# In the second attention, VectorE sums the expert rows of two batches instead of one, and TensorE takes two subtractions over from VectorE

## The edit

GpSimd no longer sums batch 1 and starts with batch 2, once both batches of the preamble are normalised (`xn_ready` 4). VectorE sums batch 1 in the preamble, after it has normalised batch 0. `rest` goes away: a bfloat16 matrix `minus`, the negated identity, is made once by ScalarE, and TensorE adds minus times the high part, later minus times the middle part, onto the bank that still holds the projection. ScalarE casts the middle and the low part straight from that bank. The first matmul of the projection alone clears the bank's flags, and `turn` waits until the low part is taken.

```diff
     def gpsimd(self, pool):
-        for m in range(1, BATCH):
+        pool.wait_ge(self.xn_ready, 4)
+        for m in range(2, BATCH):
             pool.wait_ge(self.rows_in[m % 2], 32 * (m // 2 + 1))
-            self.sum(pool, self.nc.gpsimd, m % 2, self.summed, ADDS * (m - 1), lambda: wait(pool, self.xn_ready, 2 * m - 2))
+            self.sum(pool, self.nc.gpsimd, m % 2, self.summed, ADDS * (m - 2), lambda: wait(pool, self.xn_ready, 2 * m - 2))
...
-    def take_rest(self, dve, i, u):
-        dve.wait_ge(self.high, 2 * i + u + 1)
-        self.nc.vector.tensor_tensor(self.rest[:], self.ps, self.parts[:, u, 0, :], ALU.subtract).then_inc(self.rested, 1)
-
-    def take_low(self, dve, i, u):
-        dve.wait_ge(self.middle, 2 * i + u + 1)
-        self.nc.vector.tensor_tensor(self.parts[:, u, 2, :], self.rest[:], self.parts[:, u, 1, :], ALU.subtract).then_inc(self.split, 1)
-
     def vector_first(self, dve):
-        dve.wait_ge(self.rows_in[0], 32)
-        self.sum(dve, self.nc.vector, 0, self.first_summed, 0, lambda: None)
         for u in range(2):
+            dve.wait_ge(self.rows_in[u], 32)
+            self.sum(dve, self.nc.vector, u, self.first_summed, ADDS * u, lambda: None)
             self.add_to_x(dve, 0, u)
             self.statistics(dve, 0, u)
             for part in range(4):
                 self.root(dve, part)
-            if u == 1:
-                self.take_rest(dve, 0, 0)
-                self.take_low(dve, 0, 0)
             self.normalise(dve, 0, u)
-        self.take_rest(dve, 0, 1)
-        self.take_low(dve, 0, 1)
...
     def turn(self, pe, i, u):
         pe.wait_ge(self.xn_ready, 4 * i + 2 * u + 2)
-        wait(pe, self.rested, 2 * i + u)
+        wait(pe, self.split, 2 * i + u)
...
+    def take_away(self, pe, i, u, part):
+        pe.wait_ge(self.high if part == 0 else self.middle, 2 * i + u + 1)
+        pe.matmul(self.ps, self.minus[:], self.parts[:, u, part, :], start=False, stop=True,
+                  skip_group_check=True).then_inc(self.rested if part == 0 else self.rested_again, 1)
...
     def tensor(self, pe, st, s):
+        if b and s in (5, 7):
+            self.take_away(pe, *b, (s - 5) // 2)
...
     def take_middle(self, act, i, u):
         act.wait_ge(self.rested, 2 * i + u + 1)
-        self.nc.scalar.copy(self.parts[:, u, 1, :], self.rest[:]).then_inc(self.middle, 1)
+        self.nc.scalar.copy(self.parts[:, u, 1, :], self.ps).then_inc(self.middle, 1)
+
+    def take_low(self, act, i, u):
+        act.wait_ge(self.rested_again, 2 * i + u + 1)
+        self.nc.scalar.copy(self.parts[:, u, 2, :], self.ps).then_inc(self.split, 1)
...
     def scalar(self, act, st, s):
+        if b and s == 7:
+            self.take_low(act, *b)
```

More of the change, by code:

```diff
@@ L1463, in open @@
         self.xn_t = sb("xn_t", [P, DC, SEQ], F32)
-        self.rest = sb("rest", [P, DC * SEQ], F32)
+        self.minus = sb("minus", [P, P], BF16)
         self.parts = sb("parts", [P, 2, 3, DC * SEQ], BF16)
@@ L1472, in open @@
         self.high, self.rested, self.middle, self.split = sem("high"), sem("rested"), sem("middle"), sem("split")
+        self.rested_again, self.negated = sem("rested_again"), sem("negated")
         self.written = [sem("written0"), sem("written1")]
@@ L1483, in load_rows @@
         if j == 0 and not (isinstance(i, int) and i == 0):
-            if isinstance(i, int) and (i, u) == (1, 0):
-                sp.wait_ge(self.first_summed, ADDS)
+            if isinstance(i, int) and i == 1:
+                sp.wait_ge(self.first_summed, ADDS * (u + 1))
             else:
-                sp.wait_ge(self.summed, ADDS * (2 * i + u - 2))
+                sp.wait_ge(self.summed, ADDS * (2 * i + u - 3))
         load_expert_rows(sp, self.k, 4 * i + 2 * u + j, u, j)
@@ L1538, in add_to_x @@
         dve.sem_clear(self.own)
-        if isinstance(i, int) and (i, u) == (0, 0):
-            dve.wait_ge(self.first_summed, ADDS)
+        if isinstance(i, int) and i == 0:
+            dve.wait_ge(self.first_summed, ADDS * (u + 1))
         else:
-            dve.wait_ge(self.summed, ADDS * (2 * i + u))
+            dve.wait_ge(self.summed, ADDS * (2 * i + u - 1))
         x2 = self.k.x[:, bass.ds(4 * i + 2 * u, 2), :]
@@ L1607, in vector @@
                 self.normalise(dve, *b)
[L1608 to L1611, removed]
     def vector_last(self, dve, divided):
@@ L1630, in project @@
             last = pe.matmul(self.ps[:, m * SEQ:(m + 1) * SEQ], self.wq[:, c, m, :], self.xn_t[:, c, :],
-                             start=(c == 0), stop=(c == DC - 1))
+                             start=(m == c == 0), stop=(c == DC - 1), skip_group_check=True)
         last.then_inc(self.q_ready, 1)
+    def take_away(self, pe, i, u, part):
+        pe.wait_ge(self.high if part == 0 else self.middle, 2 * i + u + 1)
+        pe.matmul(self.ps, self.minus[:], self.parts[:, u, part, :], start=False, stop=True,
+                  skip_group_check=True).then_inc(self.rested if part == 0 else self.rested_again, 1)
     def tensor_first(self, pe):
@@ L1639, in tensor_first @@
             self.project(pe, 0, u, 1)
+            if u == 0:
+                pe.wait_ge(self.negated, 1)
+            for part in range(2):
+                self.take_away(pe, 0, u, part)
     def tensor(self, pe, st, s):
@@ L1664, in take_middle @@
         act.wait_ge(self.rested, 2 * i + u + 1)
-        self.nc.scalar.copy(self.parts[:, u, 1, :], self.rest[:]).then_inc(self.middle, 1)
+        self.nc.scalar.copy(self.parts[:, u, 1, :], self.ps).then_inc(self.middle, 1)
+    def take_low(self, act, i, u):
+        act.wait_ge(self.rested_again, 2 * i + u + 1)
+        self.nc.scalar.copy(self.parts[:, u, 2, :], self.ps).then_inc(self.split, 1)
     def scalar_first(self, act):
+        self.nc.scalar.activation(self.minus[:], self.k.ident_b[:], ACT.Copy, scale=-1.0).then_inc(self.negated, 1)
         for u in range(2):
@@ L1671, in scalar_first @@
             self.take_middle(act, 0, u)
+            self.take_low(act, 0, u)
     def scalar(self, act, st, s):
```

## The computation

```python
x = x + _L0_ffn_ref(_layernorm(x, axis=-1), ...)      # 8 experts a token, weighed and summed
x = x + _L1_xattn_ref(_layernorm(x, axis=-1), ctx_1024, Wq, Wk, Wv, Wo)

q = (x_q @ Wq.T).reshape(Bq, Tq, 16, 16).transpose(0, 2, 1, 3)
scores = jnp.einsum('bhqd,bhkd->bhqk', q, k) / jnp.sqrt(16)
scores = jnp.where(causal, -jnp.inf, scores)
attn = jax.nn.softmax(scores, axis=-1)
```

## The kernel as it stood

| | |
|---|---|
| time, median of 3 runs | 1137.54 us (1134.96 to 1138.79) |
| the profiled execution, its own time | 1142.81 us |
| its span | 1140.9 us |
| second attention with its preamble | from about 741 to 958 us of the span |
| busy over the whole span | PE 83%, DVE 54%, POOL 47%, ACT 32% |

### Its profile

One profiled execution on the slowest core, in us unless ns is written; L12 is line 12 of the kernel. 1 busy time (PEld: TensorE's weight loads), 2 busy tenths in 40 slices (PEclk: granted clock), 3 DMA queues, 4 the chain that ended last, 5 costly groups with the idle time before them and its releaser, 6 DMA issues. The chain is left out here.

```text
span 1140.9 us, 21554 instructions
## 1 busy us (share of the span) xinstructions
PE 941.4 (83%) x5670; PEld 635.6 (56%) x5670; DVE 616.9 (54%) x1818; ACT 361.7 (32%) x884; POOL 535.8 (47%) x514
## 2 busy tenths in 40 slices
PE   1178788869199999999999999606788896799999
PEld 1135445447167777777777777404666674465665
DVE  6568998777144444444444444385887761333220
ACT  3526555443122222222222222111454563112211
POOL 4400676766567777777777777350524100111010
PEclk9999977798699999999999999855899997699999
DMA  6564443104466566656666776246777432000000
GB/s 217 173 163 134 98 95 89 40 25 134 134 200 208 184 215 193 216 176 197 218 213 218 220 218 197 88 198 199 210 203 200 110 82 91 0 14 5 19 19 19
DMA packets 78863, 160.69 MB, mean 141 GB/s; under 512 B 18448, under 2 KB 44048, under 8 KB 76480
## 3 DMA queue, kind: packets, MB, share of 16 engines
q1 hardware_dynamic: 59264, 112.23, 33.3%
q0 software_dynamic: 19520, 47.41, 13.3%
HBM read 118.09 MB, written 41.22 MB: 140 GB/s over the span
## 5 line engine op out<-in xcount | busy, mean ns | idle before, releaser
L1306 PE MATMUL ex_ps<-ex_w_gu,ex_rows_t 128*128 x640 | 260.7, 489 | 0.5 <-ACT ex_rows_t L1373 0.5
L1273 POOL DMA_INDIRECT expert_outs<-ex_result,slot_places x160 | 157.4, 984 | 69.0 <-DVE ex_result L1419 58.0
L1268 POOL DMA_INDIRECT ex_rows<-moe_rows,slot_tokens x160 | 153.9, 962 | 54.2 <-issue 48.8
L886 POOL DMA_INDIRECT expert_lists<-rt_number,rt_idx x128 | 124.2, 970 | 110.4 <-DVE rt_idx L993 67.8
L1325 PE MATMUL ex_ps<-ex_w_down,ex_hidden_t 96*128 x640 | 166.6, 382 | 1.0 <-DVE ex_hidden_t L1411 1.0
L621 ACT ACTIVATE a_probs<-a_ps 128x512 f32<-128x512 f32 (+1 forms) x256 | 133.3, 540 | 103.4 <-PE a_ps L483 53.7
L466 PE MATMUL a_ps<-stacked_keys,a_qst 96*128 96x256 bf16 (+1 forms) x512 | 113.2, 295 | 55.0 <-DMA stacked_keys<-k_stack 24.0
L1379 ACT ACTIVATE ex_act_g<-ex_ps 128x192 f32<-128x192 f32 x160 | 52.8, 330 | 320.2 <-PE ex_ps L1306 320.2
L1419 DVE TENSOR_SCALAR ex_result<-ex_ps,ex_rows 128x256 f32<-128x256 f32 x160 | 77.4, 484 | 93.6 <-PE ex_ps L1325 93.6
L1306 PEld LDWEIGHTS ex_ps<-ex_w_gu,ex_rows_t 128*128 128x128 f32 x640 | 109.8, 192 | 9.9 <-issue 1.8
L1325 PEld LDWEIGHTS ex_ps<-ex_w_down,ex_hidden_t 96*128 96x128 f32 x640 | 108.1, 188 | 12.2 <-issue 2.3
(11 more groups left out here) (221 smaller groups left out, 1417.9 us busy)
## 6 DMA issues: line engine op xcount, KB each, us to landing
ex_w_gu<-in_w_gu_dram SPq DMA_DIRECT2D x64, 384.0 KB, 3.5
gathered<-expert_outs SPq DMA_DIRECT2D x16, 1024.0 KB, 5.7
ex_w_down<-in_w_down_dram SPq DMA_DIRECT2D x64, 192.0 KB, 4.0
a_qst<-q_stack SPq DMA_DIRECT2D x32, 192.0 KB, 3.9
stacked_keys<-k_stack SPq DMA_DIRECT2D x32, 192.0 KB, 3.9
a_qst<-q_stack SPq DMA_DIRECT2D x32, 128.0 KB, 3.7
stacked_keys<-k_stack SPq DMA_DIRECT2D x32, 128.0 KB, 3.7
k_stack<-split_parts SPq DMA_DIRECT2D x8, 384.0 KB, 2.6
```

The lines of the kernel that those rows point to most:

```text
L886: nc.gpsimd.indirect_dma_start(k.lists, bass.IndirectOffsetOnAxis(ap=self.idx[:, t, s:s + 1], axis=0), self.number[:, t, s:s + 1], None).t ...
L1268: nc.gpsimd.indirect_dma_start(rows[:, t % R, :], None, k.xn.rearrange("t p d -> (t p) d"), bass.IndirectOffsetOnAxis(ap=k.ids[:, begin + ...
L1273: nc.gpsimd.indirect_dma_start(k.outs, bass.IndirectOffsetOnAxis(ap=k.places[:, begin + t:begin + t + 1], axis=0), result[:, t % R], None) ...
L1306: last = pe.matmul(ps[:, 2 + j % 2, 0:2 * FF], rows_t[:, j % 2, c * P:(c + 1) * P], w_gu[:, bass.ds(ring, 1), c, :].rearrange("p a n -> p ...
```

## On the chip

Change in run time: -1.5%.

The changed kernel takes 1117.95 us (1116.77 to 1124.01) where the kernel before, on the same chip, takes 1136.25 (1132.01 to 1138.79). The ratio is 0.9846, with a 95% interval of 0.9807 to 0.9884; by it the change takes 17.5 us off, and 13 to 22 are the ends. The forecast of 1120.0 was right, and the time lies in its range.

What follows compares the result with a forecast made beforehand. No engine is full; GpSimd's sums hold VectorE up in the preamble, and GpSimd's round paces the attention. Preamble -12.0 and attention -5.5 make -17.5, from 1137.5 to 1120.0 us, range 1116 to 1124.

Steps and rivals of the forecast that it cites:

- GpSimd silent in the preamble: Preamble: batch 0's root on VectorE takes 2.34 + 0.04 instead of 14.79 us, so `xn` comes 12.4 earlier.
- Batch 1's sum on VectorE: Preamble: VectorE needs 4.42 us for it, hidden while batch 0 is in TensorE and ScalarE and its bank is taken.
- The split: Preamble, batch 0's parts: 2.54 us instead of 2.10, 0.4 more, with take-aways at 0.602; no more than before at 0.384.
- The sum of -12.0: Whole preamble: 12.4 us gained on the root less 0.4 for the split.
- The attention, -5.5: Attention: four GpSimd rounds gain 4.4 us, the last sum 0.6, the last odd step about 0.5.
- 1.1 was taken: Attention: gain in us per GpSimd round, the middle of 0.6 to 1.6.
- the 0.6: Attention: the even step's first reduction comes 1.6 instead of 2.24 us after GpSimd's second add, 0.6 gained a round.
- the 0.5: Attention: further gain in us per round if the maxima are turned sooner after the even step's first reduction.
- The rival that the stall only moves: Attention: GpSimd's adds hold the cut instead of `take_low`, rounds stay 20.5, attention brings 0.5; 1125.0 us, chance 0.23.
- The rival that more comes through: Attention: rows land sooner, TensorE keeps up, half of 18.6 us, 9.3, goes; 1116.0 or less, chance 0.10.
- TensorE standing still in its queue: Attention, slower rival: take-aways wait ahead of the next scores, 2.66 us an odd step, 16.0 in all; 1141.5, chance 0.03.
- the sign was 1 us: Attention: TensorE idle behind slot 5 or 7 for over 1 us would make the attention forecast wrong.

Runs made afterwards that it cites:

- e4: The kernel before with one wait more: GpSimd starts batch 1's sum only when batch 0 is normalised; 1137.18 us, ratio 1.0004 to before.
- e1: The kernel before with only the sums changed: VectorE sums batch 1, GpSimd gated, old split kept; 1129.65 us, ratio 0.9929 to before.
- e2: The changed kernel with the sums of before, so only the split is new; 1132.47 us, ratio 0.9972 to before.
- e3: The changed kernel without GpSimd's wait for both normalised batches; 1122.21 us, ratio 0.9879 to before.
- e7: The changed kernel with a second matmul, by a matrix of zeros, ahead of each take-away; 1123.29 us, ratio 0.9869 to before.
- e8: The changed kernel with row halves from batch 3 issued one place earlier, GpSimd held until the even step's maxima are cut; 1118.11 us, ratio 0.9837 to before.
- e9: The changed kernel with the earlier rows of e8, but GpSimd starts each sum once its rows are there; 1148.15 us, ratio 1.0104 to before.
- e5: The changed kernel, but in even steps SyncE issues the next rows' second half before waiting for the maxima; 1137.28 us, ratio 0.9994 to before.

## Afterwards

### Why the prediction was right

**GpSimd silent in the preamble, -12.4 on the root.** Measured 20.94 - 8.54 = 12.40. e4 shows the cause by itself.

**Batch 1's sum on VectorE, covered.** Only just. The bank is free at 757.45 with batch 0's low part, but TensorE turns batch 1 only at 758.15, released by `xn`, whose writing ends at 758.09: the sum comes 0.6 too late for the turn. The first scores, at 766.32, follow batch 1's last take-away on TensorE without a pause (765.69 + 0.61 = 766.30). Their keys came hardly sooner: from the issue of batch 0's write to the first scores are 8.98 before (776.07 to 785.05, where TensorE waited for keys) and 8.84 after (757.48 to 766.32). The preamble now ends with both batches at once, as the forecast had it within 0.5 (773.05 and 772.6), so by these rows a faster split of batch 0 alone would bring nothing more.

**The split, +0.4 in the preamble.** The chain as forecast measured +0.11 (2.10 to 2.21): batch 0's take-aways took 0.38 and 0.39, not the 0.602 taken. The forecast had read one clock for the whole stretch. Cut finer, the clock is 1.00 from 755 to 757.5, where TensorE was busy 0.77 of 2.5, and 0.50 from 763 to 767, where batch 1's took 0.61; both ends of the bound occur. The step also missed what the split is worth beside the sums: with VectorE summing batch 1, the old subtractions would have stood 2.0 behind it (e1). The sum of -12.0 held (-12.5 measured) since both edits were made together.

**The attention, -5.5; measured -6.8 between these two profiles.** GpSimd's first adds are 19.75 apart on average (777.21 to 856.20, four rounds), against 21.11 (796.71 to 881.16): -1.36 a round where 1.1 was taken. Over the five odd steps with a sum, the distance from GpSimd's first add to the next step's first reduction fell from 9.19 to 8.65, 0.54 where 0.6 was forecast; the distance from the step's start to that add fell from 2.62 to 1.92, 0.70 where between 0 and 1.0 was allowed and 0.5 taken. The other profiles bear out the first term and not the second. With the old split, the first distance is 9.54 in e1 and 9.49 in e4, with the new one 8.71, 8.64 and 8.64 in e2, e3 and e7; the second is 1.68 and 2.02 with the old split, 2.00, 1.87 and 1.95 with the new. So the 0.6 was right or somewhat small, and the 0.5 is not shown to be there at all: the rounds of e1 and e4 are 20.23 and 20.35, 0.5 to 0.6 a round above the changed kernel's. The last odd step, without a sum, gave 1.2 instead of 0.5, and step 12 took 1.0 back (7.07 to 8.08), which the sum had not foreseen.

**The rival that the stall only moves** (1125.0) described what happens and missed its size. The cut is held instead of `take_low`, as the earlier trace rows hinted for L571; but what is left of it ends 0.6 sooner, and the round did not stay. **The rival that more comes through** (1116.0; its own terms give 1116.2) is not told from the forecast by the total, whose 13 to 22 us hold both: the attention, 6.8 shorter at most where it wanted 9.3, speaks against it.

**TensorE standing still in its queue** did not come: all 16 take-aways, and the idle time before them and before their weight loads (ns min/median/max, then us and times) in the changed kernel:

```profile
L1621 PE MATMUL a_ps<-cb_parts,cb_minus x16: 376/390/609, 755.4 to 882.8; 128*128 128x512 bf16 x16
...
  ACT cb_parts L1657: 7.9, 15
  ACT cb_parts L1661: 3.9, 5
```

TensorE's own longest wait for a take-away is the 0.77 shown above, in the preamble; in the odd steps it is 0.54 at most, where the sign was 1 us.

What stays open: the kernels with the old split do the same in steps 2 to 12, and yet before, e1 and e4 differ there, 104.41, 101.65 and 102.53; the four with the new split lie between 97.67 and 98.12. So up to 2.8 of the attention's -6.8 may be how the rows happened to land in before's profiled execution. e1's total points that way: it is 8.1 us faster than before, 12 at most, while its profile is 13.8 shorter than before's in preamble and attention. Measured from e1, the attention gained 3.5, less than the 5.5 forecast. That the sum of -17.5 met the measured 17.5 so closely may therefore be in part luck: the preamble gave half a us more than forecast, and the attention perhaps 2 us less.

### What to carry to other kernels

When two engines hold each other up, ask not only which instruction is stretched but where the other one's work stands against it: in e8's settled odd steps the sums stand beside reductions that read PSUM, and these steps last 9.1 to 9.9 where one without a sum lasts 9.2; in e9 the same sums beside a chain of tiny instructions make a step about 7 us longer. Whoever moves a stall must list what is queued behind its new place, on the engine and on the DMA queue; e4 and e5 gave their gain back there, and e8 perhaps too. And two edits that each look small can need one another: the sums alone left batch 0's split in a queue that only the other edit empties.

### What the runs showed of the hardware that was not expected

The hold goes both ways, and lies inside the reported duration. In e3 GpSimd's first add begins at 750.99, inside VectorE's add that ends at 752.00, and lasts 5.37 instead of 4.50; VectorE's next then lasts 4.87.

After a small held instruction, one more small one gets through before GpSimd's next add: in e9 L92, which follows L90 (up to 4.19 when held) and stands ahead of L94 (up to 2.19), lasts 0.16 in all twelve. A larger held one leaves no such gap: in e3 the add of 4.87 is followed by the one held for 2.61.

Size is no protection: a copy of 128x8 (L571) lasts 1.06 in the changed kernel, and 2.34 in e2, where it starts with the add of 128x1024 that it waits out.
